# Gated cross-attention block: scores computed in both orientations instead of turned on TensorE

## The edit

The scores are computed twice. With queries on the partitions, VectorE still adds the bias and takes the maximum, and nothing else is read from the sum. With keys on the partitions, the second product adds the bias and the negative maximum in PSUM, and ScalarE takes the exponential straight from it. The bias reaches PSUM in one of two ways: for two of four key tiles as a bf16 product of three parts with a stacked identity (`add_bias`), for the others as a copy by ScalarE from a bias laid out turned (`seed`). The maximum, split into a high and a low part, goes through a turn, a store and a load into two rows of the query stack, against rows of -1 in the key stack. Queries and keys are kept as two fp32r parts, three terms on 48 rows; two batches stand on rows 0 and 64, and the query rows and key rows are loaded on two queues. Context, weights and a second copy of the bias come turned in DRAM. A step is one head and four batches; a unit is two batches and one tile of 128.

```diff
 # TensorE, attention
-            def turn_scores(i, s, k, free=True):
...
-                    ins = nc.tensor.transpose(ps[:, 2 + k, t * P:(t + 1) * P], t_sb[:, w, t, k * P:(k + 1) * P], ident[:, :])
+            def scores(i):
+                e, qt, pair = i // 8, i % 8 // 2, i % 2
...
+                if last_user(2 * i + 1) >= 0:
+                    pe.wait_ge(biased, last_user(2 * i + 1) + 1)
+                for s in range(2):
+                    at = SIDE * s
+                    nc.tensor.matmul(ps[:, score_bank(2 * i + s), :], q_st[at:at + ROWS_S, u, pair, qt * P:(qt + 1) * P],
+                                     k_st[at:at + ROWS_S, u, pair, :], start=True, stop=True).then_inc(scores_done, 1)
+            def add_bias(n):
...
+                if n >= 2:
+                    pe.wait_ge(exp_done, n - 1)
+                for s in range(2):
+                    for c in range(TT):
+                        nc.tensor.matmul(ps[VW * c:VW * (c + 1), T_BANK + s, :], ident_3[:, :],
+                                         turn[:, h % 2, c, kt * S:(kt + 1) * S], start=True, stop=False)
+            def turned_scores(n):
...
+                if n % 8 == 0:
+                    pe.wait_ge(m_in[e % 2], M_LOADS * (e // 2 + 1))
+                if n % 2:
+                    pe.wait_ge(seeded, n // 2 + 1)
+                for s in range(2):
+                    at = SIDE * s
+                    ins = nc.tensor.matmul(ps[:, T_BANK + 2 * (n % 2) + s, :], k_st[at:at + ROWS_T, u, pair, kt * P:(kt + 1) * P],
+                                           q_st[at:at + ROWS_T, u, pair, :], start=False, stop=True, skip_group_check=(n % 2 == 1))
+                ins.then_inc(turned_done, 1)
+            for i in range(AHEAD):
+                scores(i)
+            add_bias(0)
...
+            for w in range(PERIODS):
+                if 2 * w + AHEAD < UNITS:
+                    scores(2 * w + AHEAD)
+                turned_scores(2 * w)
+                turned_scores(2 * w + 1)
+                if 2 * w + AHEAD + 1 < UNITS:
+                    scores(2 * w + AHEAD + 1)
+                if w >= LAG:
+                    weigh(w - LAG)
+                if w + 1 < PERIODS:
+                    add_bias(2 * w + 2)
 # ScalarE, attention
-                ins = nc.scalar.activation(t_sb[:, s % 2, t, :], t_sb[:, s % 2, t, :], ACT.Identity, bias=mx[:, s % 2, t:t + 1], scale=-1.0)
+            def exponentials(n):
+                e, r = n // 8, n % 8
+                act.wait_ge(turned_done, n + 1)
...
+                nc.scalar.activation(p_sb[:, n % RING], ps[:, bank:bank + 2, :], ACT.Exp).then_inc(exp_done, 1)
+            def seed(n):
...
+                if n >= 2:
+                    act.wait_ge(exp_done, n - 1)
+                src = seed_t[:, h % 2, kt - SPLIT:kt - SPLIT + 1, :].broadcast_to([P, 2, S])
+                copy(ps[:, T_BANK + 2:T_BANK + 4, :], src).then_inc(seeded, 1)
+            for n in range(UNITS):
+                h, r = n // 16, n % 16
+                exponentials(n)
+                if n % 2 and n + 2 < UNITS:
+                    seed(n + 2)
+                load_ahead(h, r)
+                if n // 8 + 3 < STEPS and n % 8 < 4:
+                    load_key_stack(n // 8 + 3, n % 8)
 # GpSimd, VectorE and SyncE: the maximum's path
+            def split_m(e):
...
+                pool.wait_ge(biased, 16 * (e + 1))
...
+                nc.gpsimd.tensor_copy(m_parts[:, u, :, 0, :].bitcast(F32R), src).then_inc(m_high, 1)
+                pool.wait_ge(m_high, e + 1)
+                nc.gpsimd.tensor_tensor(m_parts[:, u, :, 1, :].bitcast(F32R), src, m_parts[:, u, :, 0, :], ALU.subtract).then_inc(m_low, 1)
+            def turn_m(e):
...
+                nc.vector.transpose(m_turned[:, u], m_parts[:, u].rearrange("p s a c -> p (s a c)")).then_inc(m_ready, 1)
+            for e in range(STEPS):
+                if e + 1 < STEPS:
+                    store_m(e + 1)
+                if e + 3 < STEPS:
...
+                    for s in range(2):
+                        load_query_stack(e + 3, s)
+                if e + 1 < STEPS:
+                    load_m(e + 1)
...
+                if e >= 1:
+                    store_values(e - 1)
 # sizes, and what is prepared outside
+AHEAD = 16
+S_BANKS = 3
+laid['ctx_1024'] = _np.asarray(inputs['ctx_1024']).transpose(0, 2, 1)
+laid['bias_turned'] = _np.asarray(inputs['L0_xattn_relative_bias'])[0].transpose(0, 2, 1)
```

More of the change, by code:

```diff
@@ L122, in flamingo_kernel @@
+        p_sb = sb("p_sb", [P, RING, 2, S])
         o_sb = sb("o_sb", [P, 2, S])
         o_turned = sb("o_turned", [P, S // VW, VW])
[L124 to L138, removed]
@@ L206, in flamingo_kernel @@
         n_loaded = [sem(f"n_loaded{u}") for u in range(2)]
+        x3_loaded = [sem(f"x3_loaded{u}") for u in range(2)]
         n_high = sem("n_high")
@@ L233, in flamingo_kernel @@
         x_v = x.rearrange("b (t p) d -> b p t d", p=P)
-        c_v = ctx_in.rearrange("b (t p) d -> b p t d", p=P)
+        c_v = ctx_t.rearrange("b (j p) s -> b p j s", p=P)
         out_v = out.rearrange("b (t p) d -> b p t d", p=P)
         bias_v = rel_bias.rearrange("o h (t p) k -> (o h) p t k", p=P)
+        bias_tv = bias_t.rearrange("h (t p) q -> h p t q", p=P)
         parts_v = qk_parts.rearrange("z (j p) k s -> z p k j s", p=P)
[L238 to L256, removed]
+        values_v = values.rearrange("(j h o) (g r) s -> o g j h r s", j=J, o=2, r=VW)
         def column(v):
@@ L277, in load_weight, with load_query_stack @@
                 sp.dma_start(w_raw[:, w], src.rearrange("(j p) d -> p j d", p=P)).then_inc(weights_in[w], 16)
[L279 to L293, removed]
+            def load_query_stack(e, s):
+                u = e % STACKS
+                for dst, src in query_rows(e, s):
+                    sp.dma_start(dst.rearrange("r t s -> r (t s)").bitcast(F32), src).then_inc(stack_in[u], 16)
@@ L311, in _, with load_const @@
-                for dst, src in loads:
-                    sp.dma_start(dst, src).then_inc(consts_in, 16)
-            load_bias(0, 0)
-            sp.wait_ge(mask_done, 2)
-            for rows in (q_st, k_st):
-                sp.dma_start(rows[MROW:MROW + 1, 1, :], rows[MROW:MROW + 1, 0, :]).then_inc(mask_copied, 16)
-            def project(i, last):
-                if last:
+            def load_const(n):
+                dst, src = ((row_b[:, 0, :], row(bo)), (row_b[:, 1, :], row(b2)),
+                            (u2_sb[:, :, :], U2.rearrange("(f p) r -> p f r", p=P)),
+                            (v2_sb[0:RANK, :], V2), (v2_sb[RANK:P, :], V2),
+                            (b1_col[:, :], b1.rearrange("(f p) -> p f", p=P)))[n]
+                with nc.allow_non_contiguous_dma(reason="columns of a few numbers"):
+                    sp.dma_start(dst, src).then_inc(consts_in, 16)
@@ new lines, in load_values, with load_tokens @@
+            def load_values(i):
+                b, u = POST[i], i % 2
+                if i >= 2:
+                    sp.wait_ge(n_low, i - 1)
+                half, g = b % HALF // 2, 2 * (b % 2) + b // HALF
+                for j in range(J):
+                    sp.dma_start(n_in[:, u, j, :], values_v[half, g, j, :, 0:DH]).then_inc(n_loaded[u], 16)
+            def load_tokens(i):
+                b, u = POST[i], i % 2
+                if i >= 2:
+                    sp.wait_ge(x1_done, i - 1)
+                sp.dma_start(x3[:, u], x_v[b]).then_inc(x3_loaded[u], 16)
@@ new lines, in _ @@
+            sp.wait_ge(o_stored[0], STORED * (STEPS // 2))
+            for i in range(2):
+                load_values(i)
+            store_values(STEPS - 1)
+            for i in range(B):
+                if i + 2 < B:
+                    if i == 2:
+                        sp.wait_ge(o_stored[1], STORED * (STEPS // 2))
+                    load_values(i + 2)
+                    load_tokens(i + 2)
+                for k in range(2):
+                    sp.wait_ge(y_done, 2 * i + k + 1)
+                    sp.dma_start(out_v[POST[i], :, 2 * k:2 * k + 2], y_out[:, i % 2, 2 * k:2 * k + 2]).then_inc(y_stored[i % 2], 16)
@@ L473, in divide @@
                                         ALU.mult).then_inc(o_scaled, 1)
[L475 to L484 removed]
+            nc.gpsimd.memset(k_st[:, :, :, :].bitcast(F32), -1.0).then_inc(stacks_filled, 1)
@@ new lines, in _, with bias_tokens @@
+            pool.wait_ge(cut_high, 1)
+            nc.gpsimd.tensor_copy(ident_3[:, :], ones_3[:, :]).then_inc(ident_3_done, 1)
+            for i in range(2, B):
+                reciprocal_root(i, moments, var_eps, root_done)
+                if i == 2:
+                    split_bias(0)
+                    split_rest(0)
+                if i == 4:
+                    nc.gpsimd.memset(v_all[:, :, :, DH:VC], 1.0).then_inc(ones_col, 1)
+            split_bias(1)
+            split_rest(1)
+            def bias_tokens(i):
+                u = i % 2
+                pool.wait_ge(x3_loaded[u], 16 * (i // 2 + 1))
```

(205 more changed lines are left out.)

1146 lines of the change are left out of this document (531 added, 615 removed).

## What the kernel has to compute

```python
x = x + tanh(g_xattn) * attention(layernorm(x), ctx, ctx, mask, relative_bias, ...)
x = x + tanh(g_ffn) * ffn(layernorm(x), U1, V1, b1, U2, V2, b2)

# attention: B, S, D, H = 8, 512, 256, 16; 16 numbers per head; all fp32
q, k, v = split_heads(query @ Wq.T + bq), split_heads(ctx @ Wk.T + bk), split_heads(ctx @ Wv.T + bv)
scores = einsum('bhqd,bhkd->bhqk', q, k) / 4 + relative_bias        # bias: 1 x 16 x 512 x 512
attn = softmax(where(mask[:, None, None, :], scores, -inf), axis=-1)
out = merge_heads(einsum('bhqk,bhkd->bhqd', attn, v)) @ Wo.T + bo
# ffn: gelu(x @ U1 @ V1 + b1) @ U2 @ V2 + b2, widths 256 -> 64 -> 1024 -> 64 -> 256
```

## Where the time went without the edit

| | |
|---|---|
| median of 3 runs | 761.91 us (760.06 to 762.08) |
| profiled execution, its time | 762.26 us |
| its span | 760.5 us |
| PE (TensorE) busy | 703.7 us, 93% |
| PEld (weight load) busy | 459.9 us, 60% |
| DVE (VectorE) busy | 564.8 us, 74% |
| ACT (ScalarE) busy | 542.8 us, 71% |
| POOL (GpSimd) busy | 405.7 us, 53% |
| DMA | 83.05 MB, mean 109 GB/s |

### One profiled run, no edit

The page is one execution under the profiler, slowest core; times in us unless marked ns, Lnnn a source line. Parts: engine busy times, 40 slices in busy tenths (PEclk is TensorE's granted clock), DMA queues, the critical chain, the costliest instruction groups (busy, mean ns, idle before and its releaser), DMA issues.

```text
span 760.5 us, 13620 instructions
## 1 busy us (share of the span) xinstructions
PE 703.7 (93%) x4750; PEld 459.9 (60%) x4750; DVE 564.8 (74%) x1427; ACT 542.8 (71%) x720; POOL 405.7 (53%) x380
## 2 busy tenths in 40 slices
PE   6799867799999999999999999999999937999996
PEld 5678755466666666666666666666666535666563
DVE  4999968578778877877777788778777546766662
ACT  2477767768888888888888888888888704544643
POOL 3556554456656655665665565666665335443440
PEclk8999998999999999999999999999999967999999
DMA  6566664652633624606416326246151032234301
GB/s 200 174 220 205 210 162 164 145 117 39 152 90 64 153 72 84 145 21 141 125 33 150 102 53 150 61 97 145 35 128 43 15 110 63 83 103 135 96 28 56
DMA packets 54610, 83.05 MB, mean 109 GB/s; under 512 B 8625, under 2 KB 38865, under 8 KB 51666
## 3 DMA queue, kind: packets, MB, share of 16 engines
q1 hardware_dynamic: 46866, 74.89, 38.0%
q10 hardware_dynamic: 7680, 7.34, 3.1%
HBM read 61.22 MB, written 20.97 MB: 108 GB/s over the span
## 4 chain that ended last, share of the span: by engine, by line
PE 72%; DVE 13%; DMA 5%; issue 3%; POOL 2%; ACT 2%; SPq 2%; DVEq 0%; ACTq 0%; POOLq 0%
PE ps L1023 28%; PE ps L978 16%; PE ps L1036 16%; PE ps L930 6%; DVE xn L709 3%; DVE stats L698 2%; DMA k_st<-qk_parts_dram 2%; DVE zf L727 2%; PE ps L1133 2%; DVE x_in L709 2%; PE ps L1091 2%; PE ps L1098 2%; PE ps L1081 1%; POOL rstd L424 1%; DMA qk_parts_dram<-parts 1%
## 5 line engine op out<-in xcount | busy, mean ns | idle before, releaser
L776 DVE CUSTOM_DVE_ANT_0 t_sb<-ps,bias_sb 128x512 f32<-128x512 f32 x512 | 335.1, 685 | 110.9 <-PE ps L978 110.4
L463 POOL TENSOR_TENSOR t_sb<-mx,t_sb 128x512 f32<-128x512 f32 x256 | 261.0, 1041 | 180.7 <-DVE mx L776 180.7
L625 ACT ACTIVATE p_sb<-ps 128x1024 f32<-128x1024 f32 x256 | 258.8, 1011 | 27.0 <-PE ps L1023 27.0
L1023 PE MATMUL ps<-ident,t_sb 128*128 128x128 f32 x2048 | 267.0, 273 | 0.8 <-ACT t_sb L594 0.6
L1023 PEld LDWEIGHTS ps<-ident,t_sb 128*128 128x128 f32 x2048 | 237.6, 141 | 22.3 <-issue 3.0
L594 ACT ACTIVATE t_sb<-t_sb,mx 128x512 f32<-128x512 f32 x256 | 180.0, 715 | 57.5 <-DVE mx L776 57.5
L978 PE MATMUL ps<-k_st,q_st 97*128 97x512 bf16 x512 | 176.2, 385 | 13.0 <-DMA k_st<-qk_parts_dram 9.3
L1036 PE MATMUL ps<-p_sb,v_win 128*32 128x512 f32 x1024 | 136.2, 606 | 0.6 <-ACT p_sb L625 0.6
L978 PEld LDWEIGHTS ps<-k_st,q_st 97*128 97x128 bf16 x512 | 49.4, 97 | 125.5 <-DVE mx L776 111.9
L678 ACT ACTIVATE hT<-ps,b_col 128x512 f32<-128x512 f32 x64 | 39.7, 692 | 24.0 <-PE ps L1091 24.0
L422 POOL TENSOR_TENSOR rstd<-mv,eps_pow 128x4 f32<-128x4 f32 x16 | 8.7, 545 | 83.5 <-DVE mv L703 83.5
(11 more groups left out here) (97 smaller groups left out, 810.0 us busy)
## 6 DMA issues: line engine op xcount, KB each, us to landing
bias_sb<-xattn_relative_bias_dram SPq DMA_DIRECT2D x16, 1024.0 KB, 6.3
qk_parts_dram<-parts SPq DMA_DIRECT2D x16, 768.0 KB, 4.3
q_st<-qk_parts_dram SPq DMA_DIRECT2D x15, 384.0 KB, 7.6
k_st<-qk_parts_dram SPq DMA_DIRECT2D x15, 384.0 KB, 9.9
x_in<-in_x_dram ACTq DMA_DIRECT2D x8, 512.0 KB, 5.9
values_dram<-o_sb SPq DMA_DIRECT2D x128, 32.0 KB, 1.7
n_in<-values_dram SPq DMA_DIRECT2D x8, 512.0 KB, 4.4
x<-in_x_dram SPq DMA_DIRECT2D x8, 512.0 KB, 5.4
```

Source lines behind the costliest of these rows:

```text
L463: ins = nc.gpsimd.tensor_tensor(t_sb[:, s % 2, t, :], mx[:, s % 2, t:t + 1].broadcast_to([P, S]), t_sb[:, s % 2, t, :], ALU.subtract)
L625: nc.scalar.activation(p_sb[:, s % (2 * GROUP), 2 * p:2 * p + 2, :], ps[:, 2 + 2 * p:4 + 2 * p, :], ACT.Exp, scale=-1.0).then_inc(exp_done, 1)
L776: nc.vector.tensor_tensor_reduce(out=t_sb[:, s % 2, t, :], in0=ps[:, t % 2, :], in1=bias_sb[:, u, t, :], scale=1.0, scalar=LOWEST, op0=ALU ...
L1023: ins = nc.tensor.transpose(ps[:, 2 + k, t * P:(t + 1) * P], t_sb[:, w, t, k * P:(k + 1) * P], ident[:, :])
```

## A guess before measuring

Three engines near 3.1 us, coupled by three score banks, were to bound attention at 3.4 us a block. Start 105, sixteen units ahead 21, blocks 435 and last stage 155 sum to 716 us, range 678 to 768.

## Timing with the edit

Faster: a run takes 6.1% less time than it did.

The changed kernel takes 714.59 us (710.34 to 720.19, 4 runs) against 761.56 us for the kernel before beside it: a ratio of 0.9391, interval 0.9313 to 0.9468. Its profiled execution took 711.58 us, its span is 709.8 us. The forecast was 716 us.

The account below looks back on a forecast made before the run.

Parts of the forecast that it names:

- The block: Attention stage, one head and one batch: 3.4 us, so 128 x 3.4 = 435 us instead of 477.
- three engines near 3.1 us coupled by three banks: Attention stage: TensorE, ScalarE and VectorE near 3.1 us, coupled by three score banks, give 3.4 us a block.
- TensorE's sum: Attention block: scores 8 x 0.23, bias about 0.45, values 1.06, together 3.35 us; about 2.4 if row-half products overlap.
- near equals: Attention block: VectorE 3.0 us for four reductions and turns of the values; ScalarE 3.1 us for two exponentials and a copy.
- DMA issues should hide behind the activations.: Attention block, ScalarE: two to three DMA issues should hide behind its exponentials and copy, 3.1 us.
- The start: Before attention: projections at 10 to 11 us a batch instead of 11.7, so scores start near 105 us, not 115.
- the sixteen units ahead: Start of attention: sixteen score units run alone, priced as 32 reductions or 21 us.
- 115, 477 and 155: Kernel before, in us: start of scores, attention blocks and last stage.
- The maximum's path: Attention: GpSimd steps, turn, store, load have 13.6 us to hide; 16 us means 4.0 a block, near 790; slower overall 0.21.
- It keeps its some 155 us: Last stage, after attention: its time stays at some 155 us.

## Looking back

### Why the prediction was right, and where its steps missed

**Main cause.** In the kernel before, TensorE was busy all the time in the attention stage, 3.72 us a block of one head and one batch, and sixteen fp32 turns of 128 x 128 took 1.75 us of it. With half of those turns left out of that kernel, and nothing else changed, it took 717.2 us instead of 761.9. With ScalarE's subtraction of the maximum cut to a quarter of its columns instead, it took 759.0 us. So the turns on TensorE set the time, and the change gains by taking them away: the changed kernel takes 714.6 us, and its attention stretch fell from 470.3 to 411.1 us. That 717.2 and 714.6 are so near is chance, as the change puts other products on TensorE in the turns' place. With these kept from overlapping (both products of a pair on the same rows of the array) the kernel took 749.4 us (one run) and TensorE was full again. So exchanging turns for products alone brings 12 us, and the pairs that run side by side on two row halves bring the other 35.

**The block.** I forecast 3.4 us, as three engines near 3.1 us coupled by three banks; it is 3.21. I had left open whether TensorE's sum was 3.35 or 2.4 us. Without overlap it measured 3.48, and the block 3.46. With it, a pair is recorded at 0.50 us and TensorE is busy 2.98 us a block: the products do overlap, but that saves about 0.5 us and not 0.9. The block that I forecast is thus near the one without overlap; such a kernel (749.4 us) would still have been inside my range of 678 to 768 us. The Trainium skill, in "TensorE: Matmul & The Clock Gate", Part 3 on packing small matmuls, says that products on distinct row groups run at the same time; these traces agree, with the second of a pair ending some 0.1 us after the first. No run changed the number of banks, so the coupling that I added for them is not shown.

**Which engine binds now.** I had VectorE and ScalarE as near equals, 3.0 and 3.1 us (ScalarE's terms, 2 x 1.01 and 1.0, add up to 3.02). With VectorE's reductions cut from 0.69 to 0.42 us the kernel took 711.8 us (one run) and the block stayed at 3.19, so VectorE sets little of it. ScalarE has 2.92 us of work, and at the stage's end, where TensorE makes fewer products and ScalarE issues no loads, the block falls to just that. In the steady part TensorE and ScalarE are both busy 0.91 of the time, and no run shortened ScalarE's work, so that it binds there is argued and not shown. The runs leave open how the other 0.3 us divides between ScalarE's issues, TensorE's order and late loads. The DMA share of 0.81 is not what holds the block: from 150 to 525 us TensorE waited under 5 us for loads.

**"DMA issues should hide behind the activations."** This step missed. Issues take 0.34 to 1.65 us in ScalarE's own order, and where they outlast the running activation the next one waits: 15 us in 370 us of attention.

**The start.** I put 105 us for the first scores, and it was 102.4; I put 21 us for the sixteen units ahead, and it was 31. I had priced the reductions only. TensorE waited twice for a key stack, 5.1 and 4.9 us, and the turned scores stand behind those in its order. With the reductions shortened these waits grew to 8.7 and 7.6 us and the first product with the values came no earlier (143.4 us against 141.8), so it is the key loads that set the start. The sum also had nothing for the 8.6 us from the first turned scores to the first product with the values. The same is missing in its reckoning of the kernel before, where 115, 477 and 155 give 747 us and the span is 760.5. The clock was low there too: from 110 to some 149 us it was 0.50, and eight bias products took 1.04 us instead of 0.62. The first two blocks, which are inside the 411.1 us of the stretch, took 5.0 and 4.7 us instead of 3.2.

**The maximum's path.** As the way to a slower kernel I named this path taking 16 us on SyncE's queue. It stayed hidden: turned scores waited for it under 2 us in 375 us. But it matters for what is put behind it. With the key stacks loaded on the same queue, behind the maximum, the kernel took 759.3 us, the stretch grew from 411.1 to 453.2 us, and TensorE's weight loads waited 41 us for keys. Issuing the keys elsewhere than behind the maximum is thus a condition of the gain. The queue was not full, as SyncE stood waiting for the maximum for 187 of 410 us; a run with the keys ahead of the maximum on the same queue is not on record. The Trainium skill, in "DMA: Bandwidth & Descriptors", section on issuing engines not being separate DMA queues, says that a second issuing engine saves only the time on the sequencer to start the DMA, usually small beside the DMA itself. The sizes here agree: four key issues of a step took 1.82 us in SyncE's order, under 0.5 us each, against some 4.2 us for one to land. What cost more was their place in the order, behind a wait for the maximum.

**The last stage.** "It keeps its some 155 us" was right as a sum, 153.5 before and 156.9 after, and wrong inside: from the last product with the values to the point from which the six batches are counted it is 8.4 us shorter, and the six batches behind it take 104.0 us instead of 92.2, five of them 17.3 to 19.1 us instead of about 15.4. With one 1024-wide subtraction put back for two 512-wide ones with the bias, the kernel took 705.3 us and the six batches 93.0. The Trainium skill, in "SBUF — State Buffer", section on who interferes with whom, says that a VectorE instruction with two SBUF inputs contends with a GpSimd one that reads SBUF. The durations here agree, and show that the engine that has started goes on, and that a pair of instructions lets the other in between.

So 716 us was close to the 709.8 us of the profiled span by terms that cancel, which is luck: the blocks took 411.1 us and not 435, 24 us less. Against that stand 7 us more up to the first turned scores (133.2 and not 126), the 8.6 us behind them that the sum did not have, and 2 us more in the last stage.

### What to carry to other kernels

When one engine is busy all the time, leave out half of its suspected work first: the run shows whether that work sets the time. What the change puts in its place needs a run of its own, as here most of the gain came from how the new products overlap. Before a load moves to another queue, look at what waits stand ahead of it there and not only at the number of bytes; an engine that computes pays for its DMA issues in its own order. Here products of 49 and 51 rows gained by standing on both row halves in pairs, and one long instruction beside GpSimd cost less than two short ones.

### What the runs showed of the hardware that was not expected

- A DMA issue on ScalarE took 0.34 us, 0.60 us or, now and then, up to 1.65 us, and held the next activation by up to 1.09 us.
- A VectorE instruction of 0.74 us that came second after GpSimd had begun an addition took 2.85 us; the longer subtraction that began before GpSimd kept its 1.21 us, and GpSimd's addition went from 2.80 to 3.29 us.
- A pair of products on two row halves cost TensorE about 0.39 us, against 0.52 on one half: the overlap gave back a quarter of a pair and not a half.
- With TensorE waiting at the head of nearly every step, the mean granted clock from 300 to 400 us was 0.93 of full; in the changed kernel, without those waits, it was 1.00. At the start, where TensorE was busy 3.6 us of the 10 from 110 to 120, it was 0.50, and it stayed there until about 149 us.
